# Router on turned h: centred weights, rstd applied to the logits, and a new order around the choice

### Which function is being tuned?

```python
h = tokens(x, W_lin, b_lin)                      # 784 x 192
h = h + attention(layernorm(h), Wqkv, Wp, bp, w_q, w_k)
xg = layernorm(h).reshape(G, S, D)               # 8 x 98 x 192
logits = einsum('gsd,de->gse', xg, w_router)     # 8 experts
gate, idx = top_k(softmax(logits), 2)
# prio: running count of a token within its expert, over first and then second choices
dispatch = one_hot(prio, 30); combine = dispatch * gate
expert_in = einsum('gsec,gsd->egcd', dispatch, xg)
out = einsum('gsec,egcd->gsd', combine, relu(expert_in @ wi) @ wo)
return h + out

def layernorm(x): return (x - mean(x)) / sqrt(var(x) + 1e-5)
```

### What does the change do?

`h` instead of `xn` is turned and multiplied by the router weights. From these weights the mean over their 192 rows is taken on chip once (two matmuls against a tile of 1/192, then two subtractions). The logits, from which each token's maximum has been taken, are multiplied by `rstd`. The casts of `tri` and `ones` go from DVE to ACT. The order of work changes on PE, ACT and DVE, and POOL's `gates` waits for all four one-hots.

```diff
--- before.py
+++ after.py
@@ -114,8 +114,10 @@
 
         ACT_NORMS = (3, 4, 5, 6)
 
-        xn2t_a = sb("xn2t_a", [128, G, S])
-        xn2t_b = sb("xn2t_b", [128, G, S])
+        mean_w = sb("mean_w", [128, 128])
+        router_w = sb("router_w", [128, 2, E])
+        ht_a = sb("ht_a", [128, G, S])
+        ht_b = sb("ht_b", [128, G, S])
 
         shifted = sb("shifted", [S, G, E])
         ex = sb("ex", [S, G, E])
@@ -228,8 +230,12 @@
         u_ready = sem("u_ready")
         attn_out = sem("attn_out")
         tr2_ready = sem("tr2_ready")
-        xn2t_ready = sem("xn2t_ready")
+        ht_ready = sem("ht_ready")
         router_ready = sem("router_ready")
+        mean_w_ready = sem("mean_w_ready")
+        router_mean = sem("router_mean")
+        router_centred = sem("router_centred")
+        route_raw = sem("route_raw")
         x_hi_ready = sem("x_hi_ready")
         x_lo_ready = sem("x_lo_ready")
         route_step = sem("route_step")
@@ -251,7 +257,7 @@
         combT_psum = sem("combT_psum")
         combT_ready = sem("combT_ready")
         comb7_zero = sem("comb7_zero")
-        xn2t_zero = sem("xn2t_zero")
+        ht_zero = sem("ht_zero")
         comb7_ready = sem("comb7_ready")
         where7T_psum = sem("where7T_psum")
         where7T_ready = sem("where7T_ready")
@@ -435,10 +441,10 @@
                                [p[:, k, :] for p in wtok_part], k == 0, k == KT - 1)
                 last.then_inc(tok_ready, 1)
 
-            def transposed(g, done):
+            def transposed(src, g, done):
                 b = TURN_BANK + g % 2
-                nc.tensor.transpose(ps[0:DA, b, 0:S], xn[:, g, 0:DA], const("ident", S)[:, 0:S])
-                nc.tensor.transpose(ps[0:DB, b, 128:128 + S], xn[:, g, DA:D], const("ident", S)[:, 0:S]).then_inc(done, 1)
+                nc.tensor.transpose(ps[0:DA, b, 0:S], src[:, g, 0:DA], const("ident", S)[:, 0:S])
+                nc.tensor.transpose(ps[0:DB, b, 128:128 + S], src[:, g, DA:D], const("ident", S)[:, 0:S]).then_inc(done, 1)
 
             def turn(g):
 
@@ -447,7 +453,7 @@
                     pe.wait_ge(att_shift[0], 1)
                 elif g >= 2:
                     pe.wait_ge(xnt_lo_ready, g - 1)
-                transposed(g, tr_ready)
+                transposed(xn, g, tr_ready)
 
             def project(j, half):
 
@@ -545,21 +551,29 @@
 
             def turn2(g):
 
-                pe.wait_ge(*normed(g, 1))
+                pe.wait_ge(added, G + g + 1)
                 if g < 2:
                     pe.wait_ge(att_shift[0], 2)
                 else:
-                    pe.wait_ge(xn2t_ready, g - 1)
-                transposed(g, tr2_ready)
+                    pe.wait_ge(ht_ready, g - 1)
+                transposed(h, g, tr2_ready)
+
+            def mean_router(bank):
+
+                pe.wait_ge(mean_w_ready, 1)
+                o = ps[:, bank, 0:E]
+                mm(o, mean_w[:], const("router_a"), True, False)
+                mm(o, mean_w[:], const("router_b"), False, True).then_inc(router_mean, 1)
 
             def router(p):
 
+                pe.wait_ge(router_centred, 1)
                 for gg in (2 * p, 2 * p + 1):
-                    pe.wait_ge(xn2t_ready, gg + 1)
+                    pe.wait_ge(ht_ready, gg + 1)
                     at = gg % GH * E
                     o = ps[0:S, OUT_BANK[p // 2], at:at + E]
-                    mm(o, xn2t_a[:, gg, :], const("router_a"), True, False)
-                    last = mm(o, xn2t_b[:, gg, :], const("router_b"), False, True)
+                    mm(o, ht_a[:, gg, :], router_w[:, 0, :], True, False)
+                    last = mm(o, ht_b[:, gg, :], router_w[:, 1, :], False, True)
                 last.then_inc(router_ready, 1)
 
             def cumulate(half):
@@ -578,7 +592,7 @@
                 if g == 0:
                     pe.wait_ge(cum_used, 1)
                 elif g == 2:
-                    pe.wait_ge(xn2t_ready, G)
+                    pe.wait_ge(ht_ready, G)
                 elif g >= 3:
                     pe.wait_ge(ei_hi_ready, g - 2)
                     pe.wait_ge(ei_lo_ready[(g - 3) // GH], (g - 3) % GH + 1)
@@ -687,44 +701,46 @@
             project("k", 1)
             logits(0, 1)
             pe.wait_ge(tables_loaded, 16)
+            mean_router(7)
             residual_q(0)
             attention_out(0)
             project("v", 1)
             pe.wait_ge(proj_held["k"], 2)
+            pe.wait_ge(router_centred, 1)
             fill(2)
             logits(1, 1)
             turn2(0)
             turn2(1)
-            pe.wait_ge(proj_held["v"], 2)
-            fill(6, 0)
-            residual_q(1)
-            pe.wait_ge(xn2t_zero, 1)
-            router(0)
-            pe.wait_ge(att_shift[1], 2)
             turn2(2)
             turn2(3)
-            fill(4)
+            pe.wait_ge(proj_held["v"], 2)
+            fill(4, 0)
+            residual_q(1)
+            pe.wait_ge(ht_zero, 1)
+            router(0)
             router(1)
-            fill(3)
+            pe.wait_ge(att_shift[1], 2)
+            fill(8)
             attention_out(1)
-            fill(9)
             turn2(4)
             turn2(5)
-            fill(2)
-            pe.wait_ge(cast_ready, 2)
+            pe.wait_ge(cast_ready, 1)
             cumulate(0)
+            fill(3)
             turn2(6)
             turn2(7)
+            fill(2)
             router(2)
             router(3)
+            fill(3)
             dispatch(0)
             dispatch(1)
             dispatch(2)
-            pe.wait_ge(route_shift, 2)
             dispatch(3)
+            pe.wait_ge(route_raw, 2)
             fill(3, 0)
             cumulate(1)
-            fill(4, 0)
+            fill(6, 0)
             dispatch(4)
             dispatch(5)
             dispatch(6)
@@ -841,7 +857,7 @@
                 nc.scalar.activation(wqkv_hi[:, :, cols], wqkv[:, :, cols], ACT.Copy).then_inc(qkv_hi, 1)
 
             def turned2(g):
-                copy_turned(g, tr2_ready, xn2t_a[:, g, :], xn2t_b[0:DB, g, :], TURN_BANK + g % 2, xn2t_ready, g + 1)
+                copy_turned(g, tr2_ready, ht_a[:, g, :], ht_b[0:DB, g, :], TURN_BANK + g % 2, ht_ready, g + 1)
 
             def norm_apply(p):
                 act.wait_ge(ln_bias_ready, p - ACT_NORMS[0] + 1)
@@ -861,6 +877,12 @@
                 act.wait_ge(route_shift, half + 1)
                 gs = slice(GH * half, GH * half + GH)
                 nc.scalar.activation(ex[:, gs, :], shifted[:, gs, :], ACT.Exp).then_inc(route_exp, 1)
+
+            def cast_counts():
+
+                act.wait_ge(tables_loaded, 16)
+                nc.scalar.activation(tri[:], const("tri", S), ACT.Copy)
+                nc.scalar.activation(ones[:], const("ones", S), ACT.Copy).then_inc(cast_ready, 1)
 
             def slots_hi(g):
                 act.wait_ge(ei_hi_psum, g + 1)
@@ -938,22 +960,23 @@
             norm_apply(4)
             turned2(0)
             turned2(1)
+            turned2(2)
+            turned2(3)
             att_exps(1, 1)
             norm_apply(5)
-            turned2(2)
-            turned2(3)
             split_x(0)
+            cast_counts()
+            route_exps(0)
             split_x(1)
-            route_exps(0)
             split_in(1)
-            norm_apply(6)
             turned2(4)
             turned2(5)
             turned2(6)
             turned2(7)
+            norm_apply(6)
             split_x(2)
+            route_exps(1)
             split_x(3)
-            route_exps(1)
             for g in range(4):
                 slots_hi(g)
                 slots_lo(g)
@@ -987,6 +1010,11 @@
                 g0 = 2 * (p % GH)
                 for i in range(2):
                     (embedded, attended)[p // GH](g0 + i)
+                only_stats(p)
+
+            def only_stats(p):
+
+                g0 = 2 * (p % GH)
                 for i in range(2):
                     dve.wait_ge(added, 2 * p + i + 1)
                     nc.vector.bn_stats(stats[:, g0 + i, :], h[:, g0 + i, :]).then_inc(ln_stats, 1)
@@ -1071,7 +1099,21 @@
                 dve.wait_ge(router_ready, 2 * (half + 1))
                 step(nc.vector.tensor_reduce(cols[:, half, 0, :], lg, AX.X, ALU.max))
                 nc.vector.tensor_tensor(shifted[:, gs, :], lg, per_group(cols[:, half, 0, :]), ALU.subtract)\
+                    .then_inc(route_raw, 1)
+
+            def route_scale(half):
+                gs = slice(GH * half, GH * half + GH)
+                dve.wait_ge(route_raw, half + 1)
+                dve.wait_ge(ln_rstd, 6 + 2 * half)
+                nc.vector.tensor_tensor(shifted[:, gs, :], shifted[:, gs, :], per_group(rstd[:, gs]), ALU.mult)\
                     .then_inc(route_shift, 1)
+
+            def centre_router(bank):
+
+                dve.wait_ge(router_mean, 1)
+                for k, name in enumerate(("router_a", "router_b")):
```

(25 more changed lines are left out.)

### What did one profiled run look like?

How to read it: one execution, slowest core, us unless ns; L and a number is a source line. 1 busy time by engine, 2 the same in 40 slices (tenths; PEclk the granted TensorE clock), 3 DMA queues, 4 the chain that set the end, 5 groups by cost and what they waited for, 6 DMA issues and landing times.

```text
span 137.6 us, 2489 instructions
## 1 busy us (share of the span) xinstructions
PE 122.8 (89%) x880; PEld 107.4 (78%) x884; DVE 94.1 (68%) x230; ACT 72.4 (53%) x156; POOL 74.3 (54%) x73
## 2 busy tenths in 40 slices
PE   5899798888859899998869989999999999999990
PEld 2599697763748576476468989999999999999980
DVE  3036996996788978988766896748383929284360
ACT  0247566037372577389354770959494949472200
POOL 3045203863647764829991048396969696970000
PEclk9999999999999999997799999999999999999997
DMA  4999994000140050000000414548688865413315
GB/s 155 311 415 420 271 289 129 0 0 2 29 150 0 0 172 0 0 0 2 0 5 2 151 25 164 179 97 237 204 227 255 259 189 183 97 27 85 81 39 163
DMA packets 9015, 17.24 MB, mean 125 GB/s; under 512 B 1020, under 2 KB 5292, under 8 KB 9004
## 3 DMA queue, kind: packets, MB, share of 16 engines
q1 hardware_dynamic: 8449, 16.70, 40.2%
q10 hardware_dynamic: 555, 0.39, 0.9%
HBM read 13.90 MB, written 0.60 MB: 105 GB/s over the span
## 4 chain that ended last, share of the span: by engine, by line
PE 51%; DVE 23%; ACT 9%; POOL 6%; issue 4%; DMA 3%; SPq 1%; POOLq 0%; DVEq 0%; ACTq 0%
PE ps L405 26%; PE ps L509 23%; DMA wtok<-wtok_dram 3%; POOL rstd L1309 2%; POOL wtok_part_lo L1384 2%; DVE e L1034 2%; DVE acol L1029 2%; DVE xn L1001 2%; ACT e L822 2%; DVE whereT L1191 2%; DVE res L1294 1%; ACT xn L850 1%; DVE row_gate L1193 1%; DVE stats L992 1%; DVE w L1054 1%
## 5 line engine op out<-in xcount | busy, mean ns | idle before, releaser
L1333 POOL TENSOR_TENSOR wexp<-raw,wexp 128x768 fp32r<-128x768 f32 (+1 forms) x15 | 37.6, 2508 | 17.9 <-ACT wexp L878 13.9
L509 PE MATMUL ps<-wexp,h_hi 128*120 128x384 f32 x96 | 27.4, 353 | 0.2 <-DVE h_lo L1137 0.2
L405 PE MATMUL ps<-ei_hi,wexp 128*128 128x240 f32 x96 | 24.4, 279 | 1.3 <-ACT ei_hi L867 1.1
L509 PE MATMUL ps<-wexp,h_lo 128*120 128x192 f32 x96 | 24.1, 251 | 0.0
L405 PEld LDWEIGHTS ps<-ei_hi,wexp 128*128 128x128 f32 x96 | 18.1, 189 | 1.7 <-ACT ei_hi L867 1.2
L1162 DVE SCALAR_TENSOR_TENSOR y_rest<-ps,slot_gate,y 120x192 f32<-120x192 f32 x16 | 6.1, 414 | 18.1 <-ACT y L909 18.1
L509 PEld LDWEIGHTS ps<-wexp,h_lo 128*120 128x120 f32 x96 | 17.7, 184 | 0.0
L509 PEld LDWEIGHTS ps<-wexp,h_hi 128*120 128x120 f32 x96 | 17.4, 181 | 0.3 <-issue 0.3
L891 ACT ACTIVATE h_hi<-ps 128x480 fp32r<-128x480 f32 x24 | 13.0, 566 | 6.8 <-PE ps L405 6.8
L405 PE MATMUL ps<-filler 128*128 128x512 bf16 x44 | 14.2, 455 | 1.9 <-DVE filler L1211 1.5
L909 ACT ACTIVATE y<-ps,slot_gate 120x192 fp32r<-120x192 f32 x16 | 6.0, 420 | 17.3 <-PE ps L509 14.5
(11 more groups left out here) (141 smaller groups left out, 296.4 us busy)
## 6 DMA issues: line engine op xcount, KB each, us to landing
raw<-wexp_dram SPq DMA_DIRECT2D x8, 576.0 KB, 5.8
raw<-wexp_dram SPq DMA_DIRECT2D x8, 384.0 KB, 3.8
y_all<-y SPq DMA_DIRECT2D x27, 90.0 KB, 2.8
x<-x_dram SPq DMA_DIRECT2D x3, 588.0 KB, 6.9
raw_b<-wexp_b_dram SPq DMA_DIRECT2D x8, 192.0 KB, 4.0
small<-small_dram SPq DMA_DIRECT2D x1, 628.0 KB, 9.7
x<-x_dram SPq DMA_DIRECT2D x2, 294.0 KB, 3.8
wtok<-wtok_dram SPq DMA_DIRECT2D x2, 288.0 KB, 3.5
```

The costliest lines, as they stand in the source:

```text
L405: return nc.tensor.matmul(o, a, b, start=first, stop=last)
L509: return nc.tensor.matmul(o, a, b, start=first, stop=last, skip_group_check=True)
L1333: nc.gpsimd.tensor_tensor(w[e % 2][:, 1, a:b], raw[:, e % 2, a:b], w[e % 2][:, 0, a:b].bitcast(F32), ALU.subtract).then_inc(done, 1)
```

### What were the times without the change?

| | us |
|---|---|
| median of 2 runs | 142.03 (141.63 to 142.42) |
| profiled execution, its own time | 139.12 |
| its span | 137.6 |
| PE busy in the span | 122.8 (89%) |
| DVE busy | 94.1 (68%) |
| ACT busy | 72.4 (53%) |
| POOL busy | 74.3 (54%) |
| mean granted TensorE clock | 0.98 |

### Did it help?

Run time went up by 2.8%.

| | median us | spread | runs |
|---|---|---|---|
| before | 141.02 | 139.3 to 142.42 | 10 |
| changed | 144.27 | 143.1 to 144.8 | 11 |

The changed kernel takes 1.0278 times as long (95% interval 1.0221 to 1.0335): slower. All ratios leave out runs more than 1.5% above the fastest of their kernel (here three of the ten before), so they differ from the quotient of the medians; the means of the runs that count are 144.10 and 140.21 us, 3.9 us apart.

What follows compares the result with a forecast made beforehand. The prediction took the kernel around the change as bound by a chain from second-layer softmax of half 1 to dispatch, not by an engine. Terms +1.15 − 1.7 + 2.0 gave about +1.4 us: 143.3 us, range 141.0 to 145.6.

Steps and rivals of the forecast that it cites:

- likeliest case: Whole kernel: time within 2% of before, chance 0.79; the forecast time was 143.3 us.
- the same sum: Path to the expert loop: +1.15 − 1.7 + 2.0, about +1.4 us.
- The last softmax mean is delayed by 1.15 us: Ahead of the attention output: three short DVE steps move the mean from 51.86 to about 53.05 us, +1.15 us.
- Half 1's route shift comes 1.7 us nearer: Behind the attention output: normalisation leaves the path, half 0's choice takes part back; shift 1.7 us nearer.
- The counts and slots of half 1 come about 2 us later: Behind half 1's choice: PE reaches cumulate(1) only after dispatch 2 and 3 and three fillers, about 2 us more.
- its worst case: PE's roughly 3 us idle before dispatch 2 lowers the clock: 145.5 us; slower by over 2% had chance 0.16.
- The two fillers more: Ahead of dispatch 4: six fillers replace four, costing 0.9 us more, partly hidden under one-hots.
- POOL's mixing weights start later: Ahead of the expert loop: weights still ready near where PE turns them, so the loop just moves along.

### Why was the prediction right in its range and wrong in its likeliest case?

The prediction was 143.3 us, range 141.0 to 145.6, with 79% on "within 2%". Measured were 144.27 us and a ratio of 1.0278 (1.0221 to 1.0335): inside the range, slower as forecast, but beyond 2%, the case that had been given 16%. The time came closer than the change, and that is luck: 1.4 us more had been forecast on a base of 142.03 us, the median of two runs, and 3.9 us more were measured on a base of 141.02 us, the median of ten. On that base the same sum gives 142.4 us.

The main cause of the outcome: the change moves half 0's second one-hot (`one_hot(1)`) on VectorE (DVE) behind half 1's top-2 choice, while TensorE (PE) keeps dispatch 2 and 3, which need this one-hot, ahead of the counts of half 1 (`cumulate(1)`). The counts then wait for a one-hot that they do not use. With these two lines of DVE's order put back and all else of the change kept, the kernel took 140.46 us, ratio 1.0031 (0.9933 to 1.013) against before. With the one-hot moved alone in the kernel before, that kernel took 141.94 us, ratio 1.0142 (1.0057 to 1.0227). The rest comes from what the wait brings onto the path: dispatch 4 started 6.21 us behind half 1's route shift (the first step of its choice) before, 9.12 with the one-hot moved alone, and 10.84 with the whole change, whose choice is 1.07 us longer and whose six fillers run at the lower clock (0.65 us). With the one-hot put back the choice is as long, and dispatch 4 is 6.20 us behind the shift. With PE's list changed instead, the counts ahead of dispatch 2 and 3, it is 6.51 us; that kernel took 140.46 us in one run and 143.18 to 143.66 in three, in which the clock was low. The Trainium skill (PSUM — Partial Sum Buffer, section "Engine vs sequencer instructions") says that matmuls start and complete in program order; the trace agrees, the counts, whose input was complete at 67.03 us, ran at 70.90, behind everything that stood ahead of them.

Step by step:

- *The last softmax mean is delayed by 1.15 us, since half 0's route shift and scale come first.* The delay was near the forecast (51.86 to 53.28 us, 1.42 us, of which 0.53 lay ahead of the stretch and 0.89 in it), its weight was not. Take two kernels that both have the one-hot put back. With shift and scale ahead of the mean, half 1's route shift came 11.67 us behind the last softmax sum; with both moved behind the mean, which then started 0.88 us sooner after that sum, it came 11.70 us behind it. The times do not differ measurably (ratios 1.0031 and 0.9992, with intervals of 1% and 0.7% each way). Here DVE itself is the bound: the two steps have to be done on either side of the mean.
- *Half 1's route shift comes 1.7 us nearer, as turning h skips the normalisation.* It came 0.74 us nearer: behind the end of the mean (55.04 us) it starts 7.42 us, before 8.16 us. Normalisation did leave the path; half 0's choice, put ahead of the statistics, took most of the gain back. By the trace the choice ran from 54.96 to 58.39 us, 3.4 us, where its two parts had taken 1.0 and 1.4 us before; it now runs beside POOL's subtraction for the low part. This term and the one before come out at +0.66 us of route shift, or +0.13 counted from the softmax sum; forecast was -0.55.
- *The counts and slots of half 1 come about 2 us later, since PE must first pass dispatch 2 and 3 and three fillers.* The right mechanism, mis-sized: from the choice to the slots it is 4.38 us where it was 0.73, 3.65 us more. Dispatch 2 and 3 had been counted at 0.9 us and took 1.83; the three fillers took 1.3. This is the step of the sum that failed. PE stood idle 3.78 us, the granted clock fell to its lower level, and the prediction kept that for its worst case. With that gap filled by 14 more matmuls the clock stayed up (1.00 instead of 0.72 from 62 to 74 us) and the kernel took 142.26 instead of 144.27 us. In that kernel the slots came 1.6 us sooner behind the route shift, so nearly half of the 3.65 us is the clock's.
- *Not in the sum:* the choice of half 1 took 1.04 us more from its route shift. The scale step adds 0.22 us, and `norm_apply(7)` now lies inside it, as do waits for POOL. The two fillers more, which had been priced at 0.9 us and left out of the sum, show as nothing from slots to dispatch 4 (1.89 us, before 1.95), since the second slot step got 0.71 us shorter beside them (0.19 us, before 0.90).
- *POOL's mixing weights start later, and it does not matter.* Right for the changed kernel: with their wait undone it took 144.42 us, as with it. What was overlooked is that the wait also helps: before, these weights ran beside DVE's second slot step, which took 0.90 us and ended 0.04 us behind them; in the kernel with the one-hot put back they start later and the step takes 0.19 us. That this comes from the wait is read from the rows; no run put the one-hot and the wait back together.
- *The strongest way to over 2% slower: idle PE, lower clock, nine slow fillers, late mixing weights, 145.5 us.* Three of its four parts happened, the time came 1.2 us under it, and the likeliest case should have been built on them: the forecast itself had put PE's idling at about 3 us.

What the change bought, with the one-hot out of the way, is nothing that can be measured: the kernel with everything but that reordering is at 1.0031 (0.9933 to 1.013). Freed from the normalisation, the path to the logits runs through DVE's list (softmax, choice of half 0, residual add), and DVE has no less to do (95.0 us busy, before 94.1).

That the choice's steps wait for POOL shows in single rows. First DVE, then POOL, changed kernel:

```profile
55.40 0.77 DVE L1131 TENSOR_TENSOR chosen<-small,cols 98x32 bf16<-98x32 f32 x1
...
56.83 0.70 DVE L1143 TENSOR_TENSOR ranked<-ex,cols 98x32 f32<-98x32 f32 x1
```

```profile
55.12 1.00 POOL L1398 TENSOR_TENSOR x_lo<-xn,x_hi 98x384 fp32r<-98x384 f32 x1 [2.76 <-DVE w L1082]
56.08 0.45 POOL L1399 TENSOR_TENSOR x_lo<-xn,x_hi 98x128 fp32r<-98x128 f32 x1
56.49 0.99 POOL L1398 TENSOR_TENSOR x_lo<-xn,x_hi 98x384 fp32r<-98x384 f32 x1
```

DVE's two steps of 98x32 elements, 0.19 us long elsewhere, end at 56.17 and 57.53 us, each 0.05 us behind the end of POOL's instruction (56.12 and 57.48). The Trainium skill (SBUF — State Buffer, section "Who interferes with whom") says that a DVE instruction with two SBUF inputs contends with a GpSimd instruction that reads SBUF, that the shared port pair is an exclusive lock, and that the order of issue decides who blocks. By that rule a short step that arrives late ends just behind POOL's; the trace agrees. In half 1's choice the same two steps took 0.77 and 0.70 us; in the kernel before, one step of it took 0.90 us in this way. With half 0's shift and scale behind the mean, the two steps of half 0 took 0.19 us each, and two others met POOL instead (0.76 and 1.03 us). No run here took POOL's work away from half 1's choice, so how much of the 1.04 us is this is not measured.

### What carries over to other kernels?

Before an instruction is moved on one engine, look up who waits for it on the others, and what stands behind that wait in their fixed order: here a one-hot of 0.6 us, moved, held back for 3.9 us counts that never read it. If a reordering opens a gap of several us on TensorE, price what follows at the lower clock in the likeliest case, not in the worst: here gaps of 3.78 and 3.28 us were each followed by it. And shortening a dependency pays only if the engine at its end was waiting for it; if that engine's own list is full there, its work has to get less.

### What did the runs show of the hardware?

The clock can fall, and stay down, while TensorE works. With the counts of half 1 ahead of dispatch 2 and 3, PE paused 1.09 us and then 0.46 us, with nine fillers at full clock ahead of them; the clock fell at 68.4 us in the middle of back-to-back dispatch matmuls and stayed at the lower level to about 78.5 us (mean 0.50). One more pause, 0.90 us, lay in between, ahead of the first expert matmul at 73.38 us; from 74 us on PE had no gap: busy 10.00 of 10 us from 74 to 84, at a mean granted clock of 0.77. From the first expert matmul to the end it took 1.9 us more than in the changed kernel (68.2 against 66.3), and the same kernel had one run of 140.46 us at a clock of 1.00 beside three of 143.18 to 143.66.

The length of the pause alone does not tell what the clock will do. In the kernel before it was at 0.55 from 63.8 to 67.6 us, with no pause over 0.34 us in the 5 us ahead; with the one-hot put back it stayed up through a pause of 1.15 us. What made the difference is not shown by these runs.
